# Six low parts by VectorE out of PSUM, the last graph's LayerNorm by tiles, and new instruction orders in a four-layer graph kernel

## The edit

Six low parts go from GpSimd's list to VectorE's: `X1l` and `X2l` of two and three graphs (`X1l/0`, `X1l/2`, `X2l/2`, `X2l/1`, `X2l/3`) and `Al/0`. For these the full value is written back into bank 1 of the graph's PSUM, where both the high and the low part read it, instead of into `hid` in SBUF. In graph 3, the last one, statistics, power and normalisation of the last LayerNorm are made for tile 1 and tile 0 one after the other, both normalised by VectorE. `IDLE_PRODUCTS` (the step `ones`) goes from 5 to 3. All five lists are in a new order; graph 2's incidence matrix is loaded and multiplied first.

```diff
+LAST = (3,)
-IDLE_PRODUCTS = 5
+IDLE_PRODUCTS = 3
...
+        def kept(low, q, home):
+            return bank[q][1] if (low, q) in DV else home
...
-            def hid_high(source):
+            def hid_high(source, low):
...
-                    nc.scalar.activation(op[q][0][:, :, :], hid[q][:, 0:T, :], ACT.Copy).then_inc(sc_done[q], 1)
+                    nc.scalar.activation(op[q][0][:, :, :], kept(low, q, hid[q][:, 0:T, :]), ACT.Copy)\
+                        .then_inc(sc_done[q], 1)
...
+            def kept_low(high):
+                def step(q):
+                    dve.wait_ge(*after(high, q))
+                    nc.vector.tensor_tensor(op[q][1][:, :, :], bank[q][1], f32(op[q][0][:, :, :]), ALU.subtract)\
+                        .then_inc(dv_done[q], 1)
...
+            def attention_low(q):
+                dve.wait_ge(*after("Ah", q))
+                nc.vector.tensor_tensor(AP_[q][1], bank[q][1], f32(AP_[q][0]), ALU.subtract).then_inc(dv_done[q], 1)
...
-                nc.vector.tensor_tensor(A_[q], bank[q][1], a_buf[q][:, :, :], ALU.mult).then_inc(dv_done[q], 1)
+                nc.vector.tensor_tensor(kept("Al", q, A_[q]), bank[q][1], a_buf[q][:, :, :], ALU.mult)\
+                    .then_inc(dv_done[q], 1)
...
+            def tile_aggregate(t):
+                    own(q, f"bn4_{t}")
+                    nc.vector.bn_aggr(mv(q)[:, t, :], st(q, WHOLE)[:, t, :]).then_inc(dv_done[q], 1)
...
+            def tile_out(t):
+                    dve.wait_ge(*after(f"rs4_{t}" if q in LAST else "rs4", q))
+                    nc.vector.tensor_scalar(hid[q][:, t, :], tmp[q][:, t, :], mv(q)[:, t, 0:1], col(q, RS)[:, t:t + 1],
+                                            ALU.subtract, ALU.mult).then_inc(dv_done[q], 1)
...
+            def tile_root(t):
+                    pool.wait_ge(*after(f"aggr4_{t}", q))
+                    nc.gpsimd.tensor_tensor(col(q, RS)[:, t:t + 1], mv(q)[:, t, 1:2], minus_half[:, t:t + 1], ALU.pow)\
+                        .then_inc(gp_done[q], 1)
```

The heads of the lists, and VectorE's end:

```diff
 ORDER_SP = """
-    adj/0 x/0 adj/2 adj/1 W1 b1 x/2 adj/3 W2 x/3 x/1 vectors WT C2 h_away/0 C3 h_home/0 w C1 h_away/1 h_away/2
+    adj/2 adj/0 x/0 adj/3 adj/1 W1 x/2 x/3 b1 W2 C2 x/1 C1 h_away/0 vectors h_home/0 h_away/1 h_away/2 h_home/1
...
 ORDER_PE = """
-    Ka/0 K/0 ones Ka/2 K/2 Z/0 Ka/1 K/1 U1a/0 U1/0 U0/0 sums hT0/0 Ka/3 K/3 Z/2 sumsT Z/1 U1a/2 U1a/1 U1/1 U0/1 U1/2 U0/2
+    Ka/2 K/2 Ka/0 K/0 ones Ka/3 K/3 Z/0 Ka/1 K/1 U1a/0 U1/0 U0/0 Z/2 hT0/0 sums U1a/2 U1/2 sumsT Z/1 Z/3 U1a/1 U1/1
...
 ORDER_DV = """
...
-    bn4_0/2 aggr4/2 qinv1/1 qinv0/1 q1/1 q0/1 t4_1/1 t4_0/1 bn4_1/1 bn4_0/1 nb4/0 aggr4/1 Rl/3 out1/0 nb4/1 out1/1
-    nb4/2 out1/2 qinv1/3 qinv0/3 q1/3 q0/3 t4_1/3 t4_0/3 bn4_1/3 bn4_0/3 aggr4/3 nb4/3 out1/3
+    bn4_0/1 nb4/2 aggr4/1 Rl/3 out1/2 nb4/1 out1/1 qinv1/3 q1/3 t4_1/3 bn4_1/3 aggr4_1/3 qinv0/3 q0/3 t4_0/3 bn4_0/3
+    aggr4_0/3 out1/3 out0/3
```

More of the change, by code:

```diff
@@ L37 @@
 TINY = 1e-30
+LAST = (3,)
 FIRST_PRODUCTS = 10
-IDLE_PRODUCTS = 5
+IDLE_PRODUCTS = 3
 LEAST = 1.2e-38
 ORDER_SP = """
-    adj/0 x/0 adj/2 adj/1 W1 b1 x/2 adj/3 W2 x/3 x/1 vectors WT C2 h_away/0 C3 h_home/0 w C1 h_away/1 h_away/2
-    h_home/1 h_home/2 h_away/3 h_home/3 store1/0 store1/2 store0/2 store1/1 store0/0 store0/1 store1/3 store0/3
+    adj/2 adj/0 x/0 adj/3 adj/1 W1 x/2 x/3 b1 W2 C2 x/1 C1 h_away/0 vectors h_home/0 h_away/1 h_away/2 h_home/1
+    h_home/2 C3 h_away/3 w h_home/3 WT store1/0 store1/1 store0/0 store1/2 store0/1 store0/2 store1/3 store0/3
@@ L54 @@
-    o3a/3 s_row/0 o3/3 GTa/1 x2t/1 GT/1 P1/2 agga/2 agg/2 P1/1 GTa/3 x2t/3 GT/3 agga/1 agg/1 s_row/2 Ra/0 R/0 P1/3
-    agga/3 agg/3 s_row/1 Oa/0 O1/0 Ra/2 R/2 O0/0 s_row/3 Oa/2 O1/2 O0/2 Ra/1 R/1 Oa/1 O1/1 O0/1 Ra/3 R/3 Oa/3 O1/3
-    O0/3
+    Ka/2 K/2 Ka/0 K/0 ones Ka/3 K/3 Z/0 Ka/1 K/1 U1a/0 U1/0 U0/0 Z/2 hT0/0 sums U1a/2 U1/2 sumsT Z/1 Z/3 U1a/1 U1/1
+    U0/1 U0/2 Pa/0 Pm/0 hT0/2 Pb/0 hT0/1 U1a/3 U1/3 U0/3 ya/0 y/0 Pa/1 Pm/1 Pb/1 Pa/2 Pm/2 Pb/2 hT0/3 ya/1 Z1a/0
+    Z1/0 ya/2 y/2 X1a/0 X1/0 y/1 Pa/3 Pm/3 S2a/0 S2/0 Pb/3 Z1a/2 X2a/0 X2/0 Z1/2 Z1a/1 Z1/1 X1a/2 X1/2 vT ya/3 y/3
@@ L57 @@
+    X1a/1 X1/1 S3a/0 S2a/2 S3/0 S2/2 S2a/1 S2/1 o3a/0 o3/0 X2a/2 X2/2 X2a/1 X2/1 Z1a/3 Z1/3 S3a/2 S3/2 X1a/3 X1/3
+    S3a/1 S3/1 o3a/2 o3/2 S2a/3 S2/3 GTa/0 x2t/0 GT/0 o3a/1 o3/1 X2a/3 X2/3 P1/0 agga/0 agg/0 S3a/3 S3/3 GTa/2 x2t/2
+    GT/2 o3a/3 o3/3 s_row/0 GTa/1 x2t/1 GT/1 P1/2 agga/2 agg/2 P1/1 GTa/3 x2t/3 GT/3 agga/1 agg/1 s_row/2 Ra/0 R/0
+    P1/3 agga/3 agg/3 s_row/1 Oa/0 Ra/2 R/2 O1/0 O0/0 s_row/3 Oa/2 O1/2 O0/2 Ra/1 R/1 Oa/1 O1/1 O0/1 Ra/3 R/3 Oa/3
+    O1/3 O0/3
 """
 ORDER_SC = """
-    xh/0 BHl/0 Kh/0 BHl/2 aTh/1 W1h BHl/1 Zh/0 aTh/0 Kh/1 Kh/2 xh/2 BHl/3 h1/0 h0/0 xh/1 aTh/3 xh/3 Kh/3 Zh/2 aTh/2
@@ L60 @@
[L60 to L64, removed]
+    BHl/2 xh/0 BHl/0 Kh/2 Kh/0 BHl/3 aTh/1 W1h BHl/1 Zh/0 xh/2 aTh/3 Kh/1 xh/3 Kh/3 aTh/0 h1/0 h0/0 Zh/2 xh/1 hTh0/0
@@ new lines @@
+    C1h aTh/2 Zh/1 W2h hTh1/0 h1/1 Zh/3 h1/2 h0/2 hTh0/1 h0/1 Vh/0 hTh0/2 hTh1/1 hTh1/2 C3h h1/3 Vh/1 x1/0 x1h/0
+    h0/3 Vh/2 hTh0/3 C2h Z1h/0 X1f/0 hTh1/3 X1h/0 x1/2 x1h/2 S2h/0 x1/1 x1h/1 Vh/3 Z1h/2 Z1h/1 X2f/0 X1f/2 X1h/2
+    X2h/0 X1f/1 X1h/1 WTh S3h/0 S2h/2 x1/3 S2h/1 x1h/3 X2f/2 X2h/2 wh Z1h/3 X2f/1 X2h/1 S3h/2 X1f/3 X1h/3 x2/0 S3h/1
+    x2h/0 x2s/0 eps3/0 S2h/3 x2Th/0 GTh/0 x2/2 x2h/2 x2s/2 eps3/2 X2f/3 X2h/3 x2/1 x2h/1 S3h/3 x2s/1 x2Th/2 GTh/2
+    x3/0 tanh/0 eps3/1 leaky/0 x2Th/1 GTh/1 x3h/0 exp/0 x2/3 x2h/3 x2s/3 Ah/0 eps3/3 x2Th/3 GTh/3 x3/2 tanh/2
@@ L65 @@
     leaky/2 Rh/0 x3h/2 exp/2 x3/1 Ah/2 tanh/1 leaky/1 x3h/1 exp/1 Rh/2 x3/3 Ah/1 tanh/3 leaky/3 x3h/3 exp/3 Rh/1
-    Ah/3 Rh/3 out0/2 out0/0 out0/1 out0/3
+    Ah/3 Rh/3 out0/0 out0/2 out0/1
 """
 ORDER_DV = """
-    HT/0 Be/0 BHh/0 HT/2 Be/2 BHh/2 dmax/0 drec/0 Dn/0 Kl/0 HT/1 Be/1 BHh/1 W1l gh Zl/0 HT/3 Be/3 dmax/2 Upre1/0
-    dmax/1 BHh/3 drec/1 drec/2 Upre0/0 Dn/2 Kl/2 Dn/1 Kl/1 wcol hB1/0 bnh/0 b2half centre dmax/3 Zl/1 hTl0/0 drec/3
-    Zl/2 Upre1/1 bb Dn/3 Kl/3 Upre0/1 W2l hB1/1 Upre1/2 aggrh/0 Upre0/2 hB1/2 Zl/3 V/0 bnh/1 hTl0/1 aggrh/1 bnh/2
@@ L72 @@
[L72 to L76, removed]
@@ L77 @@
-    qinv0/0 q1/0 q0/0 t4_1/0 t4_0/0 bn4_1/0 bn4_0/0 aggr4/0 qinv1/2 qinv0/2 q1/2 q0/2 t4_1/2 t4_0/2 A/3 Rl/1 bn4_1/2
-    bn4_0/2 aggr4/2 qinv1/1 qinv0/1 q1/1 q0/1 t4_1/1 t4_0/1 bn4_1/1 bn4_0/1 nb4/0 aggr4/1 Rl/3 out1/0 nb4/1 out1/1
-    nb4/2 out1/2 qinv1/3 qinv0/3 q1/3 q0/3 t4_1/3 t4_0/3 bn4_1/3 bn4_0/3 aggr4/3 nb4/3 out1/3
+    HT/2 Be/2 BHh/2 HT/0 Be/0 BHh/0 HT/3 Be/3 BHh/3 dmax/0 drec/0 Dn/0 Kl/0 HT/1 dmax/2 Be/1 drec/2 BHh/1 W1l Zl/0
+    Dn/2 Kl/2 gh Upre1/0 dmax/1 drec/1 Dn/1 dmax/3 drec/3 Upre0/0 hB1/0 Dn/3 Kl/3 Kl/1 Zl/2 wcol bnh/0 Upre1/2
@@ new lines @@
+    centre Zl/1 hTl0/0 aggrh/0 W2l Upre1/1 b2half Upre0/1 hB1/1 Upre0/2 hB1/2 bb Zl/3 V/0 bnh/2 bnh/1 hTl0/1 hTl0/2
+    t1/0 aggrh/1 bn1/0 aggrh/2 aggr1/0 Upre1/3 V/1 Upre0/3 hB1/3 V/2 bnh/3 hTl0/3 aggrh/3 Z1l/0 t1/2 bn1/2 aggr1/2
+    t1/1 bn1/1 X1l/0 aggr1/1 wsub S2l/0 va V/3 Z1l/2 vrow Z1l/1 t1/3 bn1/3 aggr1/3 X1l/2 vsum S3l/0 S2l/2 S2l/1
+    degc/0 t2/0 X2l/2 bn2/0 aggr2/0 Z1l/3 X2l/1 S3l/2 degc/2 t2/2 bn2/2 aggr2/2 S3l/1 S2l/3 GTl/0 x2Tl/0 degc/1 t2/1
+    bn2/1 aggr2/1 rdeg/2 vc X2l/3 rdeg/0 rdeg/1 t3/0 bn3/0 aggr3/0 sv/0 S3l/3 GTl/2 degc/3 t2/3 x2Tl/2 bn2/3 aggr2/3
@@ L80 @@
+    GTl/1 x2Tl/1 A/0 t3/2 bn3/2 sv/2 aggr3/2 Al/0 GTl/3 t3/1 x2Tl/3 bn3/1 aggr3/1 sv/1 A/2 Rl/0 rdeg/3 t3/3 bn3/3
+    aggr3/3 sv/3 qinv1/0 A/1 Rl/2 qinv0/0 q1/0 q0/0 t4_1/0 t4_0/0 bn4_1/0 qinv1/2 bn4_0/0 aggr4/0 qinv0/2 q1/2 q0/2
+    t4_1/2 t4_0/2 A/3 Rl/1 nb4/0 bn4_1/2 bn4_0/2 qinv1/1 out1/0 aggr4/2 qinv0/1 q1/1 q0/1 t4_1/1 t4_0/1 bn4_1/1
+    bn4_0/1 nb4/2 aggr4/1 Rl/3 out1/2 nb4/1 out1/1 qinv1/3 q1/3 t4_1/3 bn4_1/3 aggr4_1/3 qinv0/3 q0/3 t4_0/3 bn4_0/3
+    aggr4_0/3 out1/3 out0/3
 """
 ORDER_GP = """
-    Bel/0 w_colh/0 w_coll/0 xl/0 Bel/2 w_colh/2 w_coll/2 Bel/1 w_colh/1 w_coll/1 xl/2 Bel/3 w_colh/3 w_coll/3 aTl/1
@@ L83 @@
[L83 to L87, removed]
+    Bel/2 w_colh/2 w_coll/2 Bel/0 w_colh/0 w_coll/0 xl/0 Bel/3 w_colh/3 w_coll/3 Bel/1 w_colh/1 w_coll/1 xl/2 aTl/1
@@ L88 @@
+    aTl/3 xl/3 xl/1 C1l aTl/2 aTl/0 xb/0 hTl1/0 rsh/0 Vl/0 xb/1 hTl1/1 rsh/1 rs1/0 nb1/0 hTl1/2 rsh/2 Vl/1 x1l/0
+    Vl/2 xb/2 x1b/0 C2l rs1/2 nb1/2 hTl1/3 rs1/1 nb1/1 rsh/3 x1l/2 x1l/1 C3l Vl/3 xb/3 x1b/1 X2l/0 X1l/1 rs1/3 nb1/3
+    x1l/3 WTl x1b/2 rs2/0 nb2/0 x1b/3 wl X1l/3 x2l/0 rs2/2 nb2/2 x2l/2 rs2/1 nb2/1 rs3/0 nb3/0 s8/0 x2l/1 rs2/3
+    nb2/3 x3l/0 x2l/3 rs3/2 nb3/2 s8/2 rs3/1 nb3/1 s8/1 x3l/2 Al/2 rs3/3 nb3/3 s8/3 x3l/1 Al/1 rs4/0 x3l/3 Al/3
+    rs4/2 rs4/1 rs4_1/3 rs4_0/3
 """
@@ L666, in attention_high @@
                 act.wait_ge(*after("A", q))
-                nc.scalar.activation(AP_[q][0], A_[q], ACT.Copy).then_inc(sc_done[q], 1)
+                nc.scalar.activation(AP_[q][0], kept("Al", q, A_[q]), ACT.Copy).then_inc(sc_done[q], 1)
             def incidence_low(q):
@@ L703, in scaled_eps, with gcn @@
                     .then_inc(sc_done[q], 1)
-            def gcn(name, bias):
```

(21 more changed lines are left out.)

## The computation

```python
x = _layernorm(x + L0(x, adj, W1, b1, gamma, beta, W2, b2))  # hypergraph convolution, relu, LayerNorm, convolution, + x
x = _layernorm(x + L1(x, adj, W1, b1, W2, b2, W3, b3))       # three GCN layers: adj @ (x @ W) + b, relu after two
x = _layernorm(x + L2(x, adj, W))                            # relu(concat(x, adj @ x / deg) @ W.T)
x = _layernorm(x + L3(x, adj, w, a))                         # below
# L3:
y = x @ w
s = y @ a
A = s[..., :, None] + s[..., None, :]
A = jnp.tanh(A / 8.0) * 8.0
A = jnp.where(A >= 0, A, 0.1 * A)
A = jnp.exp(A) * A_shape
A = A / jnp.sum(A, axis=-1, keepdims=True) * jnp.sum(A_shape, axis=-1, keepdims=True)
out = A @ x @ w
```

## Where the time went without the edit

| what | value |
|---|---|
| time, median of 3 runs | 130.97 us (130.65 to 131.84) |
| profiled execution: its own time | 130.62 us |
| its span, slowest core (others) | 128.8 us (127.6 to 128.8) |
| TensorE busy | 117.1 us, 91% of the span, 892 instructions |
| VectorE / ScalarE / GpSimd busy | 93.6 / 88.2 / 90.3 us |
| low part by GpSimd out of SBUF, 128x512 | 1328 ns, x12 (L1140, op_low) |
| low part by VectorE out of PSUM, 128x512 | 682 ns, x20 (L917, op_low) |
| power on GpSimd, 128x2 | 692 ns, x20 (L1219) |
| granted TensorE clock, mean of each core | 0.983 to 0.995 |

### Its profile

How to read it: one execution, slowest core, us unless ns; L and a number is a source line. 1 busy time by engine, 2 the same in 40 slices (tenths; PEclk the granted TensorE clock), 3 DMA queues, 4 the chain that set the end, 5 groups by cost and what they waited for, 6 DMA issues and landing times.

```text
span 128.8 us, 2583 instructions; the slowest of 8 cores (127.6 to 128.8 us)
## 1 busy us (share of the span) xinstructions
PE 117.1 (91%) x892; PEld 111.7 (87%) x892; DVE 93.6 (73%) x282; ACT 88.2 (68%) x173; POOL 90.3 (70%) x137
## 2 busy tenths in 40 slices
PE   6787999999999999989999999999999999997700
PEld 6676899789999999989999999999999999877600
DVE  0586999998999896943721282794888588898971
ACT  4465859719354935479797278979979899993241
POOL 5331175999488999897599999949706748967420
PEclk9999999999999999999999999999999999999997
DMA  3979974542260230000000000000000000000063
GB/s 92 239 191 363 324 263 121 136 156 81 86 161 1 81 81 8 0 0 0 0 5 0 0 0 5 3 0 0 0 5 0 0 0 0 3 5 0 3 213 113
DMA packets 6301, 8.82 MB, mean 68 GB/s; under 512 B 528, under 2 KB 3600, under 8 KB 6288
## 3 DMA queue, kind: packets, MB, share of 16 engines
q1 hardware_dynamic: 6288, 8.66, 21.8%
HBM read 6.56 MB, written 2.10 MB: 67 GB/s over the span
## 4 chain that ended last, share of the span: by engine, by line
PE 30%; POOL 29%; DVE 12%; ACT 10%; issue 7%; DMA 7%; SPq 1%; POOLq 1%; DVEq 0%
PE ps L324 22%; POOL op_low L1140 9%; DMA raw_W<-in_W_columns_dram 7%; POOL small L1219 5%; POOL tmp L1210 4%; POOL rows_low L1140 4%; DVE stats L946 2%; PE ps L450 2%; PE ps L540 2%; DVE tmp L987 2%; DVE tmp L1060 2%; POOL WT_low L1140 2%; ACT cur L630 2%; ACT op_high L656 1%; DVE op_low L917 1%
## 5 line engine op out<-in xcount | busy, mean ns | idle before, releaser
L1140 POOL TENSOR_TENSOR rows_low<-cur,rows_high 128x512 fp32r<-128x512 f32 x16 | 19.1, 1195 | 9.4 <-ACT rows_high L643 5.5
L917 DVE TENSOR_TENSOR op_low<-ps,op_high 128x512 fp32r<-128x512 f32 x20 | 13.6, 682 | 13.0 <-ACT op_high L686 12.9
L1140 POOL TENSOR_TENSOR op_low<-hid,op_high 128x512 fp32r<-128x512 f32 x12 | 15.9, 1328 | 4.2 <-ACT op_high L656 4.2
L1219 POOL TENSOR_TENSOR small<-small,minus_half 128x2 f32<-128x2 f32 x20 | 13.8, 692 | 4.2 <-DVE small L1076 4.2
L686 ACT ACTIVATE op_high<-ps 128x512 fp32r<-128x512 f32 x20 | 11.8, 588 | 7.0 <-PE ps L324 4.3
L630 ACT ACTIVATE cur<-tmp,small 128x256 f32<-128x256 f32 x16 | 8.7, 593 | 1.5 <-POOL small L1227 1.4
L711 ACT ACTIVATE hid<-ps,raw_W 128x256 f32<-128x256 f32 x16 | 6.7, 472 | 4.4 <-PE ps L324 4.4
L656 ACT ACTIVATE op_high<-hid 128x512 fp32r<-128x512 f32 x12 | 7.6, 632 | 0.7 <-DVE hid L978 0.4
L720 ACT ACTIVATE hid<-hid 128x512 f32<-128x512 f32 x8 | 5.0, 627 | 4.1 <-DVE hid L926 2.2
L649 ACT ACTIVATE rows_high<-cur 128x512 fp32r<-128x512 f32 x12 | 7.6, 630 | 0.3
L1218 POOL TENSOR_TENSOR small<-small,minus_one 128x2 f32<-128x2 f32 x12 | 2.4, 201 | 7.2 <-DVE small L955 7.0
(11 more groups left out here) (193 smaller groups left out, 425.1 us busy)
## 6 DMA issues: line engine op xcount, KB each, us to landing
adj<-in_adjT_dram SPq DMA_DIRECT2D x4, 256.0 KB, 5.5
cur<-in_x_dram SPq DMA_DIRECT2D x4, 256.0 KB, 9.5
h_blocks<-raw_W SPq DMA_DIRECT2D x4, 256.0 KB, 2.0
raw_W<-h_blocks SPq DMA_DIRECT2D x4, 256.0 KB, 3.4
out_dram<-hid SPq DMA_DIRECT2D x8, 128.0 KB, 1.8
raw_C<-in_C_dram SPq DMA_DIRECT2D x3, 256.0 KB, 5.0
raw_W<-in_W_columns_dram SPq DMA_DIRECT2D x1, 518.0 KB, 8.5
raw_W<-in_W2T_dram SPq DMA_DIRECT2D x1, 512.0 KB, 9.6
```

Source lines behind the costliest of these rows:

```text
L917: nc.vector.tensor_tensor(op[q][1][:, :, :], bank[q][0], f32(op[q][0][:, :, :]), ALU.subtract).then_inc(dv_done[q], 1)
L1140: return nc.gpsimd.tensor_tensor(dst, whole, f32(high), ALU.subtract)
L1219: nc.gpsimd.tensor_tensor(col(q, RS), mv(q)[:, :, 1], minus_half[:, :], ALU.pow)\
```

## On the chip

New time over old: 0.992, so faster.

| | before | after |
|---|---|---|
| time, median of 17 runs | 130.97 us | 129.93 us |
| ratio, 95% interval | | 0.992 (0.990 to 0.995) |
| profiled execution: its own time | 130.62 us | 130.00 us |
| its span, slowest core | 128.8 us | 128.2 us |
| its span, median core | 128.0 us | 126.65 us |

The kernel became 0.8% faster. One of the 17 runs of the changed kernel took 140.85 us with granted clocks of 0.82 to 0.90 on four of its cores; such slow runs are left out of every ratio in this document. The first view is the busy time by stretch on core 6, in the columns of the earlier trace rows.

What follows compares the result with a forecast made beforehand. TensorE was taken to bound the kernel between head and end. Zero for the moved low parts, zero for the head and 0.7 us off the end led to 130.2 us, between 128.9 and 131.5.

Steps and rivals of the forecast that it cites:

- The six moved low parts can't pay where they stand: Between head and end: low parts going from 1328 ns on GpSimd to 682 ns on VectorE gain zero, hardly any product waiting.
- The head cancels: At the start: W1 0.7 to 1.1 us later against 0.96 us of products made before it; zero, 0.7 us either way.
- 0.7 us off the end: After the statistics of the last LayerNorm: 1.25 instead of 1.66 us, plus a possible 0.3; 0.7 us saved.
- The further 0.3 us: At the end: a power of one column and an earlier start of tile 1 may add 0.3 us of gain.
- what lies behind the last normalisation: At the very end: the store behind the last normalisation was to stay as it was.
- The risk that W1 lands late: In the head: W1 over 1.5 us later through shared queues, TensorE idle that long, kernel 131.8 us; no separate chance given.

## Looking back

### Why the prediction was right, and where it was not

The forecast was 130.2 us, 0.8 us below the kernel before; measured were 129.93 us, 1.04 below, ratio 0.992 (0.990 to 0.995). Time and direction held. The account behind them did not: the forecast took all of its gain from the end of the kernel and none from the middle, and the middle gave most of it. That the time came out so near is in part luck. On the median core the end gave 0.4 us where 0.7 were forecast, the middle gave 1.1 where nothing was, and of the 1.35 us that this core gained 1.04 show in the kernel's time, which the slowest core sets.

**The main cause** of the gain is that TensorE no longer stops for low parts in the middle of the kernel. Between 42 and 121 us, from one point to another at which both kernels have made the same products, the median core saves 0.8 + 0.3 = 1.1 us. In the kernel before, TensorE's weight loads waited there four times for a low part unfinished on GpSimd, 0.2, 0.5, 0.25 and 0.34 us, 1.3 us in sum, on every core; in the changed kernel none of the four is left. (New is a wait of 0.4 us near 120 us for a low part by VectorE.) The last LayerNorm by tiles adds 0.4 us, and the head takes 0.1 back.

- **"The six moved low parts can't pay where they stand; I put this at zero" (the number held for the move alone, its ground failed).** The ground was that TensorE is busy for 19.94 of 20 us from 60 to 80 us and that hardly any product waited. Busy time of products hides a short gap: a product is recorded with 0.28 us on average, and the next begins 0.12 us after it. The spacing shows the gap, with 167 products in those 20 us before and 169 after. So does the time of the weight loads, 19.74 us before and 20.00 after, and their list of waits, with one of 0.26 us in this stretch on the same core.

  This agrees with the Trainium skill, "Trainium Kernel Development and Optimization", section Best Practices, by which the distance to the limit is judged by MFU (the multiplications made as a share of the peak) and by the busy share of weight loads, not of products.

  Of the four waits three are for low parts that stay on GpSimd, so the move does not take them away by itself; the fourth, 0.34 us at 90 us, is for a moved one. In the old orders, with the six low parts on VectorE, that fourth wait is gone and the stretch behind 81 us is 0.5 us shorter, but the three others remain, a new one costs as much ahead of 81 us, and the kernel ran at 1.000 (0.994 to 1.006) of before with the better of two placings, at 1.014 with the other. The new orders with those six on GpSimd ran at 1.026 and 1.054; in the second one step placed too early held GpSimd for 3.3 us. Only move and orders together gave 0.992.

  So what the forecast left out is what the new orders do to the middle. How much of the 1.1 us they would give without the move stays open, as steps of these four kernels were placed badly or may have been.
- **"The head cancels, zero with 0.7 us either way" (held).** W1 came 1.0 us later on the median core (9.9 to 11.0 us), within the 0.7 to 1.1 that was estimated. The first product with W1 starts 1.4 us later (12.5 to 13.9 us), with eight more products made before it (0.96 us); at the next common point the kernels are 0.1 us apart (42.69 and 42.80).
- **"0.7 us off the end" (mechanism right, size off).** With the last LayerNorm whole the stretch from the last product's end to the end of the span is 6.16 us, with tiles 5.74: 0.4 us. The statistics now end 2.41 us after the last product instead of 2.14 (forecast: no change), as each tile goes through its short dependent steps by itself instead of side by side with the other. Behind them power and normalisation take 1.15 us instead of 1.65, a little less than the 1.25 that was estimated. The further 0.3 us that a power of one column and an early tile 1 "may add" did not come: the power of one column still takes 0.62 us. And what lies behind the last normalisation, forecast to stay, became 0.2 us shorter (2.39 to 2.19); what shortened it is not shown.
- **The risk that W1 lands late and the kernel takes 131.8 us** did not come about; from 13 to 40 us TensorE's weight loads had no wait above 0.2 us on seven of the eight cores, and one of 0.65 us on the other.

One effect that the forecast did not have cost part of the gain. In the new order VectorE's two products of w and a (both inputs in SBUF) fall where GpSimd subtracts low parts, and they take up to 1.41 us each instead of 0.42. A step that graph 3 needs stood behind them. With that step put ahead of the two products, and nothing else changed, the kernel ran at 0.984 (0.981 to 0.987) of before instead of 0.992, a further 1.0 us.

### What to carry to other kernels

Where TensorE seems full, count products per microsecond and read the idle time of weight loads; a row of 19.94 of 20 us busy hid a wait of 0.26 us. In engines that work through fixed lists, moving a step to a faster engine and finding its place are one change: with the same six steps on one engine or the other, in new or old orders, five kernels ran at 0.992, 1.000, 1.014, 1.026 and 1.054 of the kernel before. Put short steps that others wait for ahead of long ones of the same engine that nobody needs soon.

### What the hardware showed that was not expected

A VectorE instruction with two inputs in SBUF waits while GpSimd runs a subtraction over SBUF. The product of 128x256 took 0.42 us without such a subtraction, 1.34 to 1.42 us when it began 0.07 to 0.24 us after a subtraction of 1.2 to 1.4 us had, and 1.08 us when it began 0.39 us after; each time it ended 0.28 or 0.29 us behind the subtraction. Begun 0.07 to 0.25 us ahead of the subtraction it took its 0.42 us. So a tenth or two of a microsecond decides. Over two profiled executions of the changed kernel 13 of 16 cores had it for one of the two products, and 3 for both; those three were the slowest, by 1.0 us or more. VectorE's low parts out of PSUM, which have one input in SBUF, are not touched: 0.69 us at 51.34 us on core 6 while GpSimd subtracted from 51.30 to 52.60.

```profile
51.34 0.69 DVE L796 TENSOR_TENSOR op_low<-ps,op_high 128x512 fp32r<-128x512 f32 x1
```

```profile
51.30 1.30 POOL L1171 TENSOR_TENSOR big_low<-raw_W,big_high 128x512 fp32r<-128x512 f32 x1
```

The Trainium skill, "SBUF — State Buffer", section "SBUF: two separate sides", states this rule: a VectorE instruction with two SBUF inputs and a GpSimd instruction that reads SBUF share one pair of ports, and whichever starts first keeps it for its whole length. The traces here agree for the subtractions, with 1.41 against 0.42 us. They do not for the power of two columns, which also reads SBUF: in the kernel before, on core 6, it ran from 54.38 to 55.07 us, and the product that began at 54.64 took 0.42 us, as on the seven other cores.

Between one and two columns the power on GpSimd hardly scales: 0.55 to 0.62 us for one column, 0.69 for two.
